# Third x tile's statistics ahead of a copy, x tile 4 started sooner, and the first drain ahead of the last attention sum

## The chip, the cores and the metric

The kernel runs on one Trainium2 chip with 8 cores. Every core runs the same program on one sequence of the batch. The metric is device time in microseconds (us) of the slowest core. The engines of a core are called PE (TensorE, matrix products), DVE (VectorE), ACT (ScalarE), POOL (GpSimd) and SP (SyncE, which only issues transfers here). DMA is the core's 16 transfer engines.

## The reference

For each of 8 sequences x (2048 rows of 1024):

```
n  = layernorm(x)
kv = n @ W.T ;  K, V = halves of kv
a  = softmax(causal(n @ K.T)) @ V
x  = x + (n + a)
m  = layernorm(x)
h  = gelu(up(rail(m)))          # 4 heads x 64 rails of width 16, each widened by 4: 16384 columns
y  = x + h @ w_cproj.T          # 16384 -> 1024
```

## The kernel before

Each core holds its whole sequence in on-chip memory as 16 tiles `x_t[:, q, :]` of 128 rows. Each engine has a program of its own, written out by hand; an engine works through its program strictly in order, and a semaphore wait stops everything behind it. Four stages follow each other.

**Values.** SP issues the 16 loads of x (line 183). POOL issues the 8 casting loads of the value weights `wv_bf`, one for each chunk c of 128 input columns (line 237). The loads of tiles 4, 5 and 6 wait on SP for chunks 2, 4 and 6 of `wv_bf`, and tiles 7 to 15 are issued right behind tile 6. For each tile q, DVE takes the statistics (`v_norm1`: lines 849, 850, 852), ACT turns them into scale and shift (lines 951 to 961) and writes the normalized tile into a slot of `xlroll` (line 970), PE transposes it (`t_norm_transpose`, line 460), DVE copies the transpose to `xl_fm` (`v_norm_out`, line 857), and PE multiplies (`t_values(qt, c0, c1)`, line 478, two matmuls for each chunk). While the weights come in, PE goes over the chunks with the first four tiles together. `t_busy` (line 488) issues small products of the identity whose result nobody reads. Tile 4's transpose waits for ACT's copy of the first finished values (`a_values_out`, line 990), and this copy stands behind tile 4's normalization in ACT's program. PE's transposes of tile 4 stand behind 42 matmuls (chunks 3 to 7 of the tiles 0 to 3, but for the last chunk of tiles 2 and 3).

**Keys and attention.** Keys (line 494), scores (line 535) and probabilities times values (line 561). DVE's `v_attend(q)` (lines 877, 881) divides the attention sum by the row sum and adds it to `x_t`, and `v_stats` takes the statistics of the second norm. ACT's `a_norm2(q)` makes them scale and shift (lines 1016 to 1022), POOL's `g_norm2(q)` writes the second normalized tile (line 303), and SP transposes it by DMA (line 200).

**Feed-forward.** `t_rails(R)` (line 585) makes the hidden columns, ACT's gelu (line 1030) writes them to `h`, and blocks of `h @ wcT` are made by a Strassen-like scheme of seven products for each step `pi` (P1 to P7, line 593), with sums `S1` to `S4` of halves of `h` made by DVE (lines 820 to 842) and differences of the weights (`T1` to `T4`) by POOL (line 320) and, for the first unit, DVE (lines 809, 813). DVE drains each product from PSUM into `x_t` or `U` (line 804, and 765 for the first `U`). The order of products is P1, P5, P7, P6, P3, P2, P4; P6 of a step waits for its first drain (of P1), and P2 for ACT's copy of `x_t` into PSUM (line 982), which waits for the same drain. ACT adds P2's result back (line 986).

**The transition** between the last two is where the second half of the change lies: DVE makes `T2` and `T4` when the weights `whi` have landed, attends tile 14, takes its statistics, makes the four S sums, attends tile 15 and only then drains. `a_table` (line 975) is a one-element call that brings in a function table of ACT ahead of its use.

## Time and profile before

| | |
|---|---|
| median of 3 runs | 1095.61 us (1094.46 to 1095.69) |
| profiled execution, its own time | 1095.29 us |
| its span, slowest core (core 2) | 1093.8 us |
| spans of the 8 cores | 1088.3 to 1093.8 us |
| PE busy | 1071.1 us, 98% of the span |
| DVE busy | 786.3 us, 72% |
| ACT busy | 476.2 us, 44% |
| POOL busy | 437.5 us, 40% |

Busy time is the sum of an engine's instructions on core 2; the span reaches from the first to the last instruction, and the execution's own time is 1.5 us more than the span of its slowest core. A wait names the engine or transfer whose result came last. Times at a row's start are us from the span's start.

### The profile page before, as it was taken

What the parts mean: (1) busy time and instruction counts of PE and PEld (TensorE: products, weight loads), DVE (VectorE), ACT (ScalarE), POOL (GpSimd) and SP (SyncE); (2) the same over time, 40 slices, a digit from 0 to 9 for tenths busy, and PEclk for the clock granted to TensorE, in tenths of its full rate; (3) what the DMA queues carried; (4) which work ended last, traced back from release to release, by engine and by line L of the source; (5) the groups of instructions that cost most, each with busy time, mean ns of one, the idle gap of its engine ahead of it and who ended that gap; (6) DMA issues with size and microseconds to landing.
All of it is one profiled execution on the core that took longest, in us unless ns stands there. A gap on an engine that the chain in (4) does not pass through costs nothing.

```text
span 1093.8 us, 17652 instructions; the slowest of 8 cores (1088.3 to 1093.8 us)
## 1 busy us (share of the span) xinstructions
PE 1071.1 (98%) x5337; PEld 475.0 (43%) x5444; DVE 786.3 (72%) x1212; ACT 476.2 (44%) x609; POOL 437.5 (40%) x461
## 2 busy tenths in 40 slices
PE   7999999998999999999999999999999999999998
PEld 5444444443444444444444444444444444444443
DVE  3740355448888778888777878787878878888787
ACT  3813332236444444444444444444444444444442
POOL 3420011134535361616262625343443526161655
PEclk9999999999999999999999999999999999999999
DMA  9934034383540404040504132231404050404034
GB/s 193 251 59 78 13 52 75 59 128 63 88 78 1 79 1 78 1 79 1 78 2 77 17 61 34 45 49 30 70 9 78 1 78 1 78 1 78 1 125 185
DMA packets 66200, 67.47 MB, mean 62 GB/s; under 512 B 42048, under 2 KB 42304, under 8 KB 65856
## 3 DMA queue, kind: packets, MB, share of 16 engines
q0 software_dynamic: 21024, 39.86, 23.4%
q1 hardware_dynamic: 45088, 26.48, 9.7%
q8 instruction: 50, 0.82, 0.3%
q14 instruction: 38, 0.31, 0.1%
HBM read 88.08 MB, written 8.39 MB: 88 GB/s over the span
## 4 chain that ended last, share of the span: by engine, by line
PE 91%; DMA 3%; issue 2%; DVE 2%; ACT 0%; POOL 0%; POOLq 0%; DVEq 0%; SPq 0%; ACTq 0%
PE PS L593 70%; PE PS L535 5%; PE PS L478 5%; PE PS L585 4%; PE PS L561 4%; PE PS L494 3%; DMA abB<-abp 2%; DMA whi<-wcT 1%; DMA x_t<-x 1%; PE PS L460 1%; DVE x_t L804 0%; DVE U L804 0%; ACT xlroll L970 0%; DVE bnst L849 0%; PE PS L548 0%
## 5 line engine op out<-in xcount | busy, mean ns | idle before, releaser
L804 DVE TENSOR_TENSOR x_t<-PS,x_t 128x512 f32<-128x512 f32 x638 | 437.7, 687 | 163.7 <-PE PS L593 161.4
L1030 ACT ACTIVATE h<-PS 128x2048 bf16<-128x2048 f32 x128 | 240.2, 1877 | 191.7 <-PE PS L585 191.7
L593 PE MATMUL PS<-T,h 128*128 128x512 bf16 x1012 | 260.6, 380 | 1.1 <-issue 1.0
L320 POOL TENSOR_TENSOR T<-wlo 128x512 bf16<-128x512 bf16 x64 | 72.0, 1152 | 292.1 <-DVE S L842 284.3
L320 POOL TENSOR_TENSOR T<-whi,T 128x512 bf16<-128x512 bf16 x120 | 139.0, 1190 | 56.3 <-DVE S L842 54.2
L986 ACT COPY x_t<-PS 128x512 f32<-128x512 f32 x128 | 74.6, 583 | 185.8 <-PE PS L593 185.8
L593 PEld LDWEIGHTS PS<-T,h 128*128 128x128 bf16 x1020 | 94.7, 98 | 119.8 <-issue 14.0
L593 PE MATMUL PS<-T,S 128*128 128x512 bf16 x500 | 129.8, 379 | 3.1 <-DVE x_t L804 2.3
L593 PE MATMUL PS<-whi,h 128*128 128x512 bf16 x495 | 130.3, 380 | 1.4 <-DVE U L804 0.6
L593 PE MATMUL PS<-whi,S 128*128 128x512 bf16 x501 | 129.8, 379 | 1.7 <-DVE x_t L804 0.9
L593 PE MATMUL PS<-wlo,h 128*128 128x512 bf16 x491 | 128.7, 379 | 1.1
L593 PE MATMUL PS<-wlo,S 128*128 128x512 bf16 x495 | 128.7, 379 | 0.7
L982 ACT COPY PS<-x_t 128x512 f32<-128x512 f32 x128 | 75.7, 591 | 78.1 <-DVE x_t L804 78.1
L804 DVE TENSOR_TENSOR U<-PS,U 128x512 f32<-128x512 f32 x120 | 81.5, 680 | 0.6 <-PE PS L593 0.6
L320 POOL TENSOR_TENSOR wlo<-whi,wlo 128x512 bf16<-128x512 bf16 x64 | 77.8, 1244 | 7.5 <-DMA whi<-wcT 5.2
L593 PEld LDWEIGHTS PS<-T,S 128*128 128x128 bf16 x512 | 49.8, 98 | 63.8 <-issue 4.3
L593 PEld LDWEIGHTS PS<-whi,S 128*128 128x128 bf16 x512 | 48.5, 97 | 64.8 <-issue 12.6
L593 PEld LDWEIGHTS PS<-wlo,h 128*128 128x128 bf16 x512 | 50.1, 98 | 60.4
L593 PEld LDWEIGHTS PS<-wlo,S 128*128 128x128 bf16 x508 | 49.6, 98 | 59.9 <-issue 0.2
L303 POOL TENSOR_SCALAR xlroll<-x_t,rstd,nmr 128x1024 bf16<-128x1024 f32 x15 | 18.8, 1256 | 132.1 <-ACT nmr L1022 132.1
L593 PEld LDWEIGHTS PS<-whi,h 128*128 128x128 bf16 x512 | 45.0, 98 | 59.7 <-issue 14.3
L309 POOL DMA_DIRECT2D wlo<-wcT x64 | 34.8, 556 | 66.8 <-PE PS L593 64.4
(88 smaller groups left out, 974.7 us busy)
## 6 DMA issues: line engine op xcount, KB each, us to landing
wlo<-wcT POOLq DMA_DIRECT2D x64, 256.0 KB, 7.6
whi<-wcT POOLq DMA_DIRECT2D x64, 256.0 KB, 10.9
x_t<-x SPq DMA_DIRECT2D x16, 512.0 KB, 9.6
y<-x_t SPq DMA_DIRECT2D x17, 256.0 KB, 2.3
y<-x_t SPq DMA_DIRECT2D x7, 512.0 KB, 2.7
wv_bf<-wvT POOLq DMA_DIRECT2D x8, 256.0 KB, 16.1
wk_bf<-wkT POOLq DMA_DIRECT2D x8, 256.0 KB, 6.8
abA<-abp POOLq DMA_DIRECT2D x1, 1024.0 KB, 11.4
```

What stands on the lines that cost most here:

```text
L309: e.dma_start(out=wlo[u % 2][:, i, :], in_=wc_h[zc * 128:(zc + 1) * 128, :]).then_inc(d_wlo[u % 2], 16)
L320: i = e.tensor_tensor(out=out[:, z, :], in0=a[:, z, :], in1=b[:, z, :], op=ALU.subtract)
L478: i = e.matmul(PS[:, po + eh * 512: po + eh * 512 + 512], xl_fm[:, c, qt * 128:(qt + 1) * 128], wv_bf[:, c, eh * 512:(eh + 1) * 512], star ...
L494: i = e.matmul(bank(bk + kbb), wk_bf[:, c, j * 128:(j + 1) * 128], xl_fm[:, c, t0:t0 + 512], start=(c == 0), stop=(c == NCH - 1))
L535: return e.matmul(PS[:, po:po + wdt], xl_fm[:, c, q * 128:(q + 1) * 128], kf[:, c, kb * 512:kb * 512 + wdt], start=(c == 0), stop=(c == NC ...
L561: i = e.matmul(bank(4 + 2 * (q % 2) + eh), PT_of(q)[:, kt, :], vt[:, kt, eh * 512:(eh + 1) * 512], start=(kt == 0), stop=(kt == q))
L585: i = e.matmul(bank(bk + zi).rearrange("p (s t) -> p s t", s=2), railw[r0:r0 + 32, cc, hh, :], rows[r0:r0 + 32], start=True, stop=True)
L593: i = e.matmul(bank(bk), A[:, z, j * 128:(j + 1) * 128], B[:, z, :], start=(first and z == 0), stop=(z == 3), skip_group_check=True)
L804: e.tensor_tensor(out=acc, in0=bank(bk), in1=acc, op=ALU.add).then_inc(v_cpe, 1)
L982: e.copy(out=bank(3), in_=x_t[:, pi % 8, 0:512]).then_inc(a_pre, 1)
L986: e.copy(out=x_t[:, pi % 8, 0:512], in_=bank(3)).then_inc(a_out, 1)
L1030: e.activation(out=h[Bk % 2][:, R % 2, :, :, :].rearrange("p z s t -> p z (s t)"), in_=bank(bk, 4).rearrange("p (z k) -> p z k", k=512), f ...
```

## The change

In the opening, DVE takes the statistics of tile 2 ahead of the copy of tile 1's transpose. PE makes chunk 1 of tiles 0 and 1 ahead of tile 2's transposes, and the 20 small products become 16 ahead of chunk 1 and 16 behind the transposes. SP issues the load of tile 4 when chunk 1 has landed, not chunk 2.

In the transition, DVE drains P1 of step 0 ahead of `v_attend(15)`; tile 14's statistics move from behind `v_attend(14)` to behind the copy of `U` in step 0; ACT makes tile 14's scale and shift together with tile 15's, in step 1, and two table calls fall away. Tile 14's second norm goes to a buffer of its own, `xl14`, so that POOL and `v_S2(1)` wait for other events.

```diff
--- before.py
+++ after.py
@@ -57,7 +57,7 @@
     chalf = sb("chalf", [128, 1], F32, 67392)
     cneg1 = sb("cneg1", [128, 1], F32, 67424)
     cone = sb("cone", [128, 1], F32, 67456)
-    warm = sb("warm", [128, 6], F32, 67488)
+    warm = sb("warm", [128, 4], F32, 67488)
     wk_bf = sb("wk_bf", [128, 8, 1024], BF16, 68096)
     wv_bf = sb("wv_bf", [128, 8, 1024], BF16, 84480)
 
@@ -77,6 +77,7 @@
 
 
     U = sb("U", [128, 8, 512], F32, 68096)
+    xl14 = sb("xl14", [128, 1024], BF16, 207360)
     xl15 = sb("xl15", [128, 1024], BF16, 209408)
     wlo = [sb("wlo0", [128, 4, 1024], BF16, 92672), sb("wlo1", [128, 4, 1024], BF16, 182784)]
     whi = [sb("whi0", [128, 4, 1024], BF16, 141824), sb("whi1", [128, 4, 1024], BF16, 190976)]
@@ -151,7 +152,7 @@
         return PT_last if q == 15 else PT_lo[q % 2] if q < 8 else PT_hi[q % 2]
 
     def xl2(q):
-        return xl15[:] if q == 15 else xlroll[:, q % 4, :]
+        return xl15[:] if q == 15 else xl14[:] if q == 14 else xlroll[:, q % 4, :]
 
     NP = 12
 
@@ -179,7 +180,7 @@
     def sync_program(e):
         for q in range(NT):
             if 4 <= q <= 6:
-                e.wait_ge(d_wv[2 * (q - 3)], 16)
+                e.wait_ge(d_wv[(1, 4, 6)[q - 4]], 16)
             e.dma_start(out=x_t[:, q, :], in_=x_h[q * 128:(q + 1) * 128, :]).then_inc(d_x[q], 16)
         for q in range(NP, NT):
             e.wait_ge(a_xl, q + 1)
@@ -298,8 +299,8 @@
         e.wait_ge(a_nm2, q + 1)
         if q >= 4:
             e.wait_ge(d_l2[q - 4], 16)
-        if q == 15:
-            e.wait_ge(p_pv, NT)
+        if q >= 14:
+            e.wait_ge(p_pv, 14)
         e.tensor_scalar(out=xl2(q), in0=x_t[:, q, :], scalar1=rstd[:, q:q + 1],
                         scalar2=nmr[:, q:q + 1], op0=ALU.mult, op1=ALU.add).then_inc(g_xl2, 1)
 
@@ -353,10 +354,11 @@
         t_norm_transpose(e, 1, 1)
         t_values(e, 0, 0, 1)
         t_values(e, 1, 0, 1)
-        t_busy(e, 20)
-        t_norm_transpose(e, 2, 0)
+        t_busy(e, 16)
         t_values(e, 0, 1, 2)
         t_values(e, 1, 1, 2)
+        t_norm_transpose(e, 2, 0)
+        t_busy(e, 16)
         t_values(e, 2, 0, 2)
         for qt in range(3):
             t_values(e, qt, 2, 3)
@@ -693,8 +695,8 @@
         v_norm1(e, 0)
         v_norm1(e, 1)
         v_norm_out(e, 0, 0)
+        v_norm1(e, 2)
         v_norm_out(e, 1, 1)
-        v_norm1(e, 2)
         v_norm1(e, 3)
         v_norm_out(e, 2, 0)
         v_norm_out(e, 3, 1)
@@ -732,7 +734,7 @@
                 v_T4(e)
             if 2 <= q <= NT:
                 v_attend(e, q - 2)
-            if 2 <= q <= NT:
+            if 2 <= q < NT:
                 e.wait_ge(v_x2, q - 1)
                 v_stats(e, q - 2, v_bn2, v_aggr2)
             if q == NT:
@@ -746,9 +748,9 @@
                 tt = pi % 8
                 if pi == 8 * NU - 1:
                     break
+                v_drain(e, pi, 1, 0, x_t[:, tt, 0:512])
                 if pi == 0:
                     v_attend(e, NT - 1)
-                v_drain(e, pi, 1, 0, x_t[:, tt, 0:512])
                 if 1 <= Bk < NB - 1 and j == 1:
                     v_S1(e, Bk + 1)
                 v_drain(e, pi, 2, 1, x_t[:, tt + 8, 512:1024])
@@ -769,6 +771,9 @@
                     v_S4(e, Bk + 1)
                 if Bk == 0 and j == 1:
                     v_S1(e, 1)
+                if pi == 0:
+                    e.wait_ge(v_x2, NT - 1)
+                    v_stats(e, NT - 2, v_bn2, v_aggr2)
                 v_drain(e, pi, 5, 1, x_t[:, tt, 512:1024])
                 if Bk == 0 and j == 1:
                     v_S2(e, 1)
@@ -829,7 +834,7 @@
         i = Bk % 2
         e.wait_ge(v_s1, Bk + 1)
         if Bk == 1:
-            e.wait_ge(d_l2[14], 16)
+            e.wait_ge(d_l2[10], 16)
         e.tensor_tensor(out=S2[i][:], in0=S1(i), in1=A11(i), op=ALU.subtract).then_inc(v_s2, 1)
 
     def v_S4(e, Bk):
@@ -920,9 +925,6 @@
         a_norm2(e, NT - 3)
         a_table(e, AF.Gelu, 2)
         a_gelu_out(e, 1, 0)
-        a_table(e, AF.Ln, 3)
-        a_norm2(e, NT - 2)
-        a_table(e, AF.Gelu, 4)
         for Bk in range(NB):
             if Bk == 0:
                 a_first_half(e, 0)
@@ -930,9 +932,10 @@
                 a_first_half_out(e, 0)
                 a_gelu_out(e, 3, 4)
                 a_first_half(e, 1)
+                a_norm2(e, NT - 2)
                 a_norm2(e, NT - 1)
                 a_first_half_out(e, 1)
-                a_table(e, AF.Gelu, 5)
+                a_table(e, AF.Gelu, 3)
                 continue
             if Bk < NB - 1:
                 a_gelu_out(e, 2 * Bk + 2, 4)
```

The next rows are VectorE's program from its second `v_norm1` on; `bnst` and `mv` hold statistics, `xl_fm` is the copy of a transpose, `PS` is PSUM. First before, then with the change.

```order
5 L849 BN_STATS bnst<-x_t 128x6
6 L850 BN_STATS bnst<-x_t 128x6
7 L852 BN_AGGR mv<-bnst 128x2
8 L857 COPY xl_fm<-PS 128x8x128 x2
9 L849 BN_STATS bnst<-x_t 128x6
10 L850 BN_STATS bnst<-x_t 128x6
11 L852 BN_AGGR mv<-bnst 128x2
```

```order
8 L862 COPY xl_fm<-PS 128x8x128
9 L854 BN_STATS bnst<-x_t 128x6
10 L855 BN_STATS bnst<-x_t 128x6
11 L857 BN_AGGR mv<-bnst 128x2
12 L862 COPY xl_fm<-PS 128x8x128
```

The second of the two copies (tile 1's) now stands behind tile 2's statistics.

TensorE's program at the same place: line 488 (490 after) are the small products, 460 (462) the transposes of a tile, 478 (480) the value products. First before, then with the change.

```order
4 L460 MATMUL PS<-eye,xlroll 128x128 x8
5 L478 MATMUL PS<-wv_bf,xl_fm 128x512 x4
6 L488 MATMUL PS<-eye 128x128 x20
7 L460 MATMUL PS<-eye,xlroll 128x128 x8
8 L478 MATMUL PS<-wv_bf,xl_fm 128x512 x14
9 L460 MATMUL PS<-eye,xlroll 128x128 x8
10 L478 MATMUL PS<-wv_bf,xl_fm 128x512 x42
```

```order
4 L462 MATMUL PS<-eye,xlroll 128x128 x8
5 L480 MATMUL PS<-wv_bf,xl_fm 128x512 x4
6 L490 MATMUL PS<-eye 128x128 x16
7 L480 MATMUL PS<-wv_bf,xl_fm 128x512 x4
8 L462 MATMUL PS<-eye,xlroll 128x128 x8
9 L490 MATMUL PS<-eye 128x128 x16
10 L480 MATMUL PS<-wv_bf,xl_fm 128x512 x10
11 L462 MATMUL PS<-eye,xlroll 128x128 x8
12 L480 MATMUL PS<-wv_bf,xl_fm 128x512 x42
```

Four of the fourteen value products moved ahead of tile 2's transposes.

VectorE's program in the transition, from `v_attend(14)` on: 877 and 881 (882, 886 after) are an attention sum, 820 to 842 (825 to 847) the S sums, 804 (809) drains, 765 (767) the copy to `U`, and 849 to 852 (854 to 857) statistics. First before, then with the change.

```order
169 L881 SCALAR_TENSOR_TENSOR x_t<-PS,rl,x_t 128x1024 [waits p_pv,g_t1,v_rl]
170 L849 BN_STATS bnst<-x_t 128x6 [waits v_x2]
172 L852 BN_AGGR mv<-bnst 128x2 [waits v_bn2]
173 L820 TENSOR_TENSOR S_0_97<-h_93 128x1024 [waits a_gelu]
176 L842 TENSOR_TENSOR S_0_99<-h_93,S_0_95 128x1024 [waits v_s2,d_l2_12]
177 L877 RECIPROCAL rl<-rsum 128x1 [waits a_exp]
178 L881 SCALAR_TENSOR_TENSOR x_t<-PS,rl,x_t 128x1024 [waits p_pv,g_t1,v_rl]
179 L804 TENSOR_TENSOR x_t<-PS,x_t 128x512 [waits p_cpz] x2
181 L765 COPY U<-PS 128x512 [waits p_cpz]
182 L804 TENSOR_TENSOR x_t<-PS,x_t 128x512 [waits p_cpz] x2
183 L849 BN_STATS bnst<-x_t 128x6 [waits v_x2]
```

```order
170 L886 SCALAR_TENSOR_TENSOR x_t<-PS,rl,x_t 128x1024 [waits p_pv,g_t1,v_rl]
171 L825 TENSOR_TENSOR S_0_98<-h_94 128x1024 [waits a_gelu]
174 L847 TENSOR_TENSOR S_0_100<-h_94,S_0_96 128x1024 [waits v_s2,d_l2_12]
175 L809 TENSOR_TENSOR x_t<-PS,x_t 128x512 [waits p_cpz]
176 L882 RECIPROCAL rl<-rsum 128x1 [waits a_exp]
177 L886 SCALAR_TENSOR_TENSOR x_t<-PS,rl,x_t 128x1024 [waits p_pv,g_t1,v_rl]
178 L809 TENSOR_TENSOR x_t<-PS,x_t 128x512 [waits p_cpz]
180 L767 COPY U<-PS 128x512 [waits p_cpz]
181 L854 BN_STATS bnst<-x_t 128x6 [waits v_x2]
184 L809 TENSOR_TENSOR x_t<-PS,x_t 128x512 [waits p_cpz] x2
185 L854 BN_STATS bnst<-x_t 128x6 [waits v_x2]
```

The statistics left the place ahead of the S sums and stand between the `U` copy and the next drain; one drain passed the last attention sum.

## Rows read from the trace of the kernel before

**Rows 1.** Cores: span and mean granted TensorE clock

```profile
core 2: 1093.8 us, clock 0.998
core 6: 1092.9 us, clock 1.000
```

**Rows 2.** Chain that ended last, opening, core 2: start, us, what

```profile
32.62 0.45 PE PS L460 x8
```

**Rows 3.** Timeline of core 2, opening: start, us, instruction

```profile
13.70 0.68 DVE L849 BATCH_NORM_STATS2 bnst<-x_t 128x6 f32<-128x512 f32 x1
...
17.95 1.01 PE L460 MATMUL PS<-eye,xlroll 128*128 128x128 bf16 x8 [2.31 <-ACT xlroll L970]
```

**Rows 4.** Windows of core 2; the last three numbers are granted clock, DMA share, GB/s

```profile
14.28:17.69 3.41, 1.36 (x22) 1.10 (x19) 2.29 (x6) 2.12 (x7) 0.00 (x0) 1.00 1.08 167
17.69:21.10 3.41, 3.15 (x14) 1.72 (x15) 0.69 (x1) 2.02 (x7) 2.17 (x2) 0.50 1.08 164
```

**Rows 5.** Line 183, stretch 1.95 to 2.1: load of x tile 2

```profile
DMA to landing us min/median/max: 9.6/9.6/9.6
```

**Rows 6.** Line 183, stretch 17 to 18.5: load of x tile 4

```profile
L183 SPq DMA_DIRECT2D x_t<-x x1: 328/328/328, 18.0 to 18.0; - x1
...
DMA to landing us min/median/max: 8.4/8.4/8.4
```

**Rows 7.** Line 237, stretch 2.45 to 2.9: chunk 1 of wv_bf, issued at 2.4

```profile
DMA to landing us min/median/max: 12.6/12.6/12.6
```

**Rows 8.** Line 237, stretch 5.5 to 6.1: chunks 6 and 7 of wv_bf

```profile
L237 POOL DMA_DIRECT2D wv_bf<-wvT x2: 580/584/588, 5.0 to 5.6; - x2
...
DMA to landing us min/median/max: 20.0/21.4/22.7
```

**Rows 9.** DMA queues, stretch 15.1 to 21: packets, MB, share of 16 engines

```profile
q0 software_dynamic: 532, 0.96, 107.3%
```

**Rows 10.** DMA queues, stretch 22.5 to 26

```profile
q1 hardware_dynamic: 180, 0.68, 59.6%
q0 software_dynamic: 125, 0.22, 43.7%
```

**Rows 11.** Waits of TensorE on core 6, 20 to 36: us in total, times, longest

```profile
PE PS L460 <- ACT vt L990: 1.2, 1, 1.2
```

**Rows 12.** Waits of TensorE on core 2, 246 to 262

```profile
PE PS L593 <- DVE x_t L804: 2.3, 1, 2.3
```

**Rows 13.** Waits of TensorE on core 0, 246 to 262

```profile
PE PS L593 <- DVE x_t L804: 0.3, 1, 0.3
```

**Rows 14.** Timeline of VectorE on core 2, transition

```profile
251.75 0.69 DVE L849 BATCH_NORM_STATS2 bnst<-x_t 128x6 f32<-128x512 f32 x1
...
253.26 0.71 DVE L820 TENSOR_TENSOR S<-h 128x1024 bf16<-128x1024 bf16 x1
254.08 1.50 DVE L826 TENSOR_TENSOR h<-h 128x1024 bf16<-128x1024 bf16 x1
...
257.98 0.15 DVE L877 RECIPROCAL rl<-rsum 128x1 f32<-128x1 f32 x1
...
259.44 1.28 DVE L804 TENSOR_TENSOR x_t<-PS,x_t 128x512 f32<-128x512 f32 x2
```

**Rows 15.** Timeline of TensorE on core 2, steps 0 to 2

```profile
255.46 1.03 PE L593 MATMUL PS<-wlo,h 128*128 128x512 bf16 x4
...
267.56 1.02 PE L593 MATMUL PS<-T,S 128*128 128x512 bf16 x4
...
276.48 1.04 PE L593 MATMUL PS<-whi,h 128*128 128x512 bf16 x4
```

**Rows 16.** Timeline of ScalarE on core 2, step 1 to step 2

```profile
270.37 0.20 ACT L1016 ACTIVATE tmpln<-mv 128x1 f32<-128x1 f32 x1
...
271.25 0.57 ACT L986 COPY x_t<-PS 128x512 f32<-128x512 f32 x1
...
275.00 0.59 ACT L982 COPY PS<-x_t 128x512 f32<-128x512 f32 x1
```

## The prediction

> **What bounds the kernel now.** The slowest core decides, so I started with the view of the cores: core 2 ends last, core 6 closely behind it [rows 1]. The page gives PE 98% of core 2's span, so time can only be had where PE waits or runs slowly. The chain of waits shows two such places that the change touches. The first is the opening, up to PE's transposes of x tile 4, which start at 32.62 [rows 2]. The second is the step from attention to feed-forward, where PE waits 2.3 us for a drain on core 2 [rows 12]. What follows either place is ordered by semaphores relative to PE, so a shift there should reach the end whole.
>
> In the opening one chain stands out: DVE begins tile 2's statistics at 13.70, behind tile 1's copy, and PE, which has waited 2.31 us, begins tile 2's transposes at 17.95, thus 4.25 us later [rows 3]. PE is busy for only 1.36 of the 3.41 us up to 17.69, and in the next 3.41 us the granted clock is 0.50, the lower of the two levels (1.2 GHz) [rows 4]. PE is busy for 3.15 us of that stretch, so the low clock costs 3.15/2 = 1.6 us.
>
> **The change part by part, opening.** Tile 2 lands at about 2.0 + 9.6 = 11.6 [rows 5]. DVE can begin its statistics there instead of at 13.70; with the same 4.25 us behind it, the transposes could begin at 15.9 instead of 17.95. Chunk 1 lands at 2.4 + 12.6 = 15.0 [rows 7], so its four products for tiles 0 and 1 (four such products take 1.03 us with the last one's tail [rows 15], some 0.9 start to start) fit between 15.1 and 16.0, where PE stood idle. Tile 2's transposes then begin at 16.0. Tile 1's copy gets behind 1.6 us of statistics and slips from about 13.1 to 13.3, which delays two products by 0.2 us in front of a wait for chunk 1 anyway: nothing. The 16 small products now stand behind the transposes. I estimate them at 1.0 us; they lie in the time in which DVE copies the transposes and PE could not go on.
>
> Before, from the start of tile 2's transposes to those of tile 4 it took 32.62 - 17.95 = 14.7 us [rows 2, 3], of which 1.6 were the low clock. Four products less (-0.9) and 16 small ones more (+1.0) leave 13.2. PE's own work would then reach tile 4's transposes at 16.0 + 13.2 = 29.2. I take the clock to stay high: between 14.3 and 17.7 PE would now be busy for some 2.6 us instead of 1.36.
>
> That is early enough to meet the weights. Chunk 7 lands at 5.6 + 22.7 = 28.3 [rows 8], and ten products (2.2 us) stand between its arrival and tile 4's transposes: not before 30.5. Starting tile 4 sooner shifts this. While the POOL queue q0 had the transfer engines to itself it took all of them; once x tiles flowed it fell to 43.7% against 59.6% for SP's q1 [rows 9, 10]. Tile 4 took 8.4 us from issue to landing [rows 6] and in the stretch up to 21 none of its data moved: q1 has no row there, though it was issued at 18.0. Issued at 15.0 it should flow from about 19 to 23.5, and chunks 4 and 5 wait for it. But then tile 5, gated by chunk 4, starts later too, and q0 gets the engines back in between. q0 loses the same half share for about as long, so I put chunk 7 between 27.4 and 29.2, middle 28.0. Tile 4's transposes then start at 28.0 + 2.2 = 30.2 (29.5 to 31.4), a gain of **2.4 us** (1.2 to 3.1).
>
> The DMA page of the Trainium skill ("DMA: Bandwidth & Descriptors", Queues, rings and completion order) says that each transfer engine takes turns between the queues that have work. It speaks against starting tile 4 sooner, since q0 would lose half of its share 3 us earlier. The trace agrees with the 44% in rows 10. By that rule alone, with no later start of tile 5 to make up for it, chunk 7 would land some 1.5 us late and the gain of the opening would be 0.9 us.
>
> Why start tile 4 sooner at all? On core 6 PE waited 1.2 us at tile 4's transposes for ACT's copy of the first values [rows 11], which stands behind tile 4's normalization on ACT. Had tile 4 stayed where it was, landing at 18.0 + 8.4 = 26.4, this wait would eat most of the opening's gain. Landing at 23.5 it is off the path. Queued behind tile 4 on SP are tiles 5 to 15; of these tile 5 is late next, and I see about half a microsecond of room for it.
>
> **Transition.** DVE's chain on core 2, from the end of attention sum 14: statistics 251.75 to 253.26 (1.51), then four S sums. The first took 0.71, the second 1.50 while POOL was at work on the same memory [rows 14]. Without the statistics, the first S sum begins at 251.7. POOL is busy there, so I price three of them at 1.50 and one at 0.71, with 0.1 between them 5.6 us in all: the drain of P1 begins at 257.3 instead of 259.44. The bounds are 256.5, where P1 itself ends (255.46 + 1.03 [rows 15]), and 258.2, with all four at 1.50.
>
> From there to P6 of step 1, DVE is the bound: the drains of P1, P2, P7, the `U` copy, the drains of P3 and P4 and the next drain of P1 are seven at 0.64, 4.5 us; attention sum 15 takes 259.44 - 257.98 = 1.5; two sets of statistics take 3.0; a pause between two drains 0.2. In all 9.2 us, so PE's P6 of step 1 begins at 266.5 instead of 267.56 [rows 15]: a gain of **1.0 us** (0.1 to 1.8). The 2.3 us wait of rows 12 thus doesn't vanish: 1.5 us of statistics are moved from ahead of it to where PE waits 0.65 us once more.
>
> On ACT, two table calls are gone where it waited anyway. The norm of tile 14 is now queued ahead of the addition of P2, next to tile 15's, and adds 271.25 - 270.37 = 0.9 us ahead of the copy at 275.00 on which P2 of step 2 waits [rows 16]. With PE 1.0 us ahead, P2 is due at 276.48 - 1.0 = 275.5 [rows 15], and the copy ends at 275.00 - 1.0 + 0.9 + 0.6 = 275.5. So the delay just fits; without that cover it would cost up to 0.9 us. POOL normalizes tile 14 some 15 us later and then tile 15, so unit 1's weights are issued about as late as before; they have long to go. The second norm's new buffer and the waits changed with it cost nothing, as they name events long past.
>
> On core 0 PE waits only 0.3 us in place of 2.3 [rows 13]. Here P1 bounds the first drain and the 9.2 us chain from it ends later than before: I expect a loss of 0.4 us on such cores. They end well ahead of core 2.
>
> The sum for core 2: 2.4 + 1.0 = 3.4 us off its span of 1093.8, that is 1090.4. The profiled execution took 1095.29 us, 0.3 below the median of the runs shown; its time would be 1091.9 and the median **1092.2 us**.
>
> **Rivals.**
> *The opening gives little.* Chunk 7 lands near 30, or PE, idle until chunk 1, still gets the lower clock for a stretch of 3.4 us (1.6 us, partly hidden behind chunk 7). For it: q0 loses its share sooner [rows 10]. Against it: PE's idle time in the stretch shrinks to under 1 us, and core 6, with much the same pauses as core 2, has a mean clock of 1.000 [rows 1], so the fall is a near thing already. Gain 0.4 there and 0.9 in the transition: 1094.3.
> *The moved rows cancel in the transition.* S sums at 1.50 each, ACT's extra norm uncovered: 0 there, 2.4 in the opening: 1093.2.
> *Both go better.* Chunk 7 at 27.4, S sums at 0.71: 3.1 + 1.8 = 4.9, less what core 6 keeps: 1090.9.
> *Slower.* Chunk 7 is starved until tile 4 and tile 5 have both passed. No gain in the opening is left once it lands after 30.4, and the kernel is slower than before by 2.2 us once it lands beyond 30.4 + 1.0 + 2.2 = 33.6. Halving q0's share for the whole of tiles 4 and 5, with nothing given back, makes 3 or 4 us: 28.3 + 4 = 32.3 is still short, at 34.5 the time would be 1098.7. The rows speak against it, since q1's share in rows 10 is only 16 points above q0's.
> *It does nothing:* PE's waits are replaced one for one, 1095.6. The free time of DVE before 13.70 speaks against it.
>
> **How the numbers follow.** Forecast 0.54; opening gives little 0.16; transition cancels 0.10; better 0.10; slower 0.06; nothing 0.04. About 0.2% (2.2 us, 1093.4) is what a measurement of this kernel can tell from no change. Faster: nearly all of the forecast (0.50), better (0.10), half of "cancels" (0.06): 0.66. Slower 0.08, as a part of "does nothing" and of "little" could fall there. The same: 0.26. The low end of the range is the better case less half a microsecond, 1090.4, the high end the case of a weak opening plus 0.3, 1094.6; beyond them lie the slower case, most of "nothing" and a little of the better one.
>
> **What would show it.** In the changed kernel's trace: DVE's third pair of statistics starts at 11.7 and tile 2's transposes at 16.0; no stretch of clock 0.50 between 14 and 25; tile 4's load issued at 15.0; its transposes at 30.2; a wait of PE for the last chunk of weights of up to 1 us. In the transition, shifted by 2.4: the wait ahead of P6 of step 0 gone, a new one near 0.65 us ahead of P6 of step 1, and the distance from P1 of step 0 to P6 of step 1 down from 12.1 to 11.1. Wrong would be the prediction if chunk 7 landed after 30, if the clock fell anew, or if another core, with the weights for feed-forward late, ended last without having gained.

## The result, and the profile after

The median of the changed kernel is 1091.78 us (1091.63 to 1092.81, 7 runs), beside 1095.65 us for the kernel before on the same chip. All medians here and below leave out the executions in which the cores of a die show a lower granted clock and a time some per cent longer (one of seven of the kernel before, at 1139.3 us). The ratio is 0.9968, interval [0.9958, 0.9977]: faster by 0.32%. Forecast were 1092.2 us and a span of 1090.4; the span of the profiled execution is 1090.2. Most line numbers are 2 to 5 higher than before (the transposes are L462, values L480, drains L809, P products L595).

The view of the cores, with the slowest, the core that was slowest before [rows 1] and core 5:

```profile
core 1: 1090.2 us, clock 1.000
core 2: 1087.8 us, clock 1.000
core 5: 1089.8 us, clock 1.000
```

All eight clocks are 1.000. Core 2 gained 6.0 us and is now the third of the eight to finish; core 1 is the slowest. So the end must be read on other cores than the one forecast. I take the opening on core 2 first, where the rows of before are.

DVE in the opening of core 2 (start, us, instruction, idle time before it):

```profile
11.26 0.69 DVE L854 BATCH_NORM_STATS2 bnst<-x_t 128x6 f32<-128x512 f32 x1 [1.01 <-DMA x_t<-x]
```

PE in the same opening:

```profile
15.77 0.61 PE L462 MATMUL PS<-eye,xlroll 128*128 128x128 bf16 x8
...
27.59 2.32 PE L480 MATMUL PS<-wv_bf,xl_fm 128*128 128x512 bf16 x10 [0.59 <-DMA wv_bf<-wvT]
29.74 0.61 PE L462 MATMUL PS<-eye,xlroll 128*128 128x128 bf16 x8
```

The two windows of [rows 4] on the same core (the third number from the end is the granted clock):

```profile
14.28:17.69 3.41, 3.36 (x45) 2.57 (x42) 2.09 (x4) 2.61 (x7) 1.20 (x1) 1.00 1.09 156
17.69:21.10 3.41, 3.41 (x24) 1.80 (x22) 0.69 (x1) 0.50 (x1) 1.20 (x1) 1.00 0.98 212
```

The statistics of tile 2 start when it lands, its transposes at 15.77 instead of 17.95 [rows 3], and PE is busy for 3.36 of 3.41 us where it was busy for 1.36. The second window, at 0.50 before, has the full clock (2.4 GHz). PE reaches tile 4's transposes at 29.74, with one short wait for the last chunk of weights.

The loads of tile 4, then of chunks 6 and 7 of `wv_bf`, on core 2 (first and last issue, and time from issue to landing):

```profile
L184 SPq DMA_DIRECT2D x_t<-x x1: 328/328/328, 14.3 to 14.3; - x1
...
DMA to landing us min/median/max: 8.9/8.9/8.9
L238 POOL DMA_DIRECT2D wv_bf<-wvT x2: 593/598/602, 5.0 to 5.5; - x2
...
DMA to landing us min/median/max: 20.0/20.9/21.9
```

Tile 4 lands at 23.2, chunk 7 at 27.4, 0.8 us sooner than in [rows 8] although tile 4 started 3.7 us sooner. On core 1 it lands at 28.3, 0.2 us later than before. Over the eight cores tile 4 starts 2.1 us sooner in the mean (15.1 against 17.2), and chunk 7 lands at 27.7 in the mean, before and now: it moved with the core, not with the change. Queues on core 2 from 22 to 24 (packets, MB, share of 16 engines), before:

```profile
q0 software_dynamic: 90, 0.17, 51.3%
q1 hardware_dynamic: 78, 0.32, 51.2%
```

Now:

```profile
q0 software_dynamic: 176, 0.32, 102.5%
q1 hardware_dynamic: 12, 0.02, 7.4%
```

Tile 4 is nearly through and tile 5 has not begun to flow, so the weights have the engines almost to themselves.

On core 1 the stage of the values holds something new. DVE there (start, us, instruction):

```profile
50.50 0.69 DVE L854 BATCH_NORM_STATS2 bnst<-x_t 128x6 f32<-128x512 f32 x1 [1.65 <-DMA x_t<-x]
...
52.01 0.67 DVE L862 COPY xl_fm<-PS 128x1024 bf16<-128x1024 bf16 x1
```

PE on core 1 at that place:

```profile
52.94 1.24 PE L480 MATMUL PS<-wv_bf,xl_fm 128*128 128x512 bf16 x5 [1.03 <-DVE xl_fm L862]
```

DVE waits 1.65 us for x tile 13; behind the statistics of tile 13 stands the copy of tile 9, for which PE waits 1.03 us. On core 1 tile 13 landed at 43.6 before and lands at 50.4 now, since the loads of the key weights, which follow tile 4's pass on POOL, are issued from 29.8 instead of 31.1 and share the transfer engines with it; experiments 3 and 8 test this.

The transition is read on core 5, since there `T2` waits for `whi` as on core 2 before. VectorE:

```profile
245.31 1.23 DVE L814 TENSOR_TENSOR T<-whi,T 128x2048 bf16<-128x2048 bf16 x1 [3.59 <-DMA whi<-wcT]
...
250.01 1.29 DVE L825 TENSOR_TENSOR S<-h 128x1024 bf16<-128x1024 bf16 x1
251.41 1.45 DVE L831 TENSOR_TENSOR h<-h 128x1024 bf16<-128x1024 bf16 x1
252.97 1.50 DVE L838 TENSOR_TENSOR S<-h 128x1024 bf16<-128x1024 bf16 x1
254.64 0.69 DVE L847 TENSOR_TENSOR S<-h,S 128x1024 bf16<-128x1024 bf16 x1 [0.17 <-DVE S L838]
255.25 0.68 DVE L809 TENSOR_TENSOR x_t<-PS,x_t 128x512 f32<-128x512 f32 x1
```

TensorE (P1 and P6 of step 0, P6 of step 1, the hidden columns of step 2, P2 of step 2):

```profile
253.85 1.03 PE L595 MATMUL PS<-wlo,h 128*128 128x512 bf16 x4
...
256.44 1.03 PE L595 MATMUL PS<-T,S 128*128 128x512 bf16 x4
...
264.38 1.02 PE L595 MATMUL PS<-T,S 128*128 128x512 bf16 x4 [0.26 <-DVE x_t L809]
...
268.79 0.39 PE L587 MATMUL PS<-xl_fm,abA 32*128 32x512 bf16 x4
...
273.27 1.02 PE L595 MATMUL PS<-whi,h 128*128 128x512 bf16 x4
```

ScalarE, the copies that answer to [rows 16]:

```profile
268.69 0.56 ACT L989 COPY x_t<-PS 128x512 f32<-128x512 f32 x1
...
272.44 0.59 ACT L985 COPY PS<-x_t 128x512 f32<-128x512 f32 x1
```

The first drain comes 1.40 us behind the start of P1, before 3.98 [rows 14, 15]. The wait ahead of P6 of step 0 is gone, the one ahead of P6 of step 1 is 0.26 us, and P1 to that P6 takes 264.38 - 253.85 = 10.53 us, before 12.10 [rows 15]. ACT's copy ends at 273.03, P2 starts at 273.27, 0.46 us behind the start of the hidden columns ahead of it (272.81), before 0.33.

The slowest core of before against the two slowest of now, by starts on TensorE's timelines:

| stretch | before, core 2 | after, core 1 | after, core 5 |
|---|---|---|---|
| start to tile 4's transposes | 32.46 | 30.59 (-1.87) | 29.89 (-2.57) |
| to the first key product | 46.38 | 47.41 (+1.03) | 46.23 (-0.15) |
| to P1 of step 0 | 176.62 | 176.21 (-0.41) | 177.73 (+1.11) |
| to the hidden columns of step 2 | 16.50 | 14.67 (-1.83) | 14.94 (-1.56) |
| to the end | 821.84 | 821.32 (-0.52) | 821.01 (-0.83) |
| sum | 1093.8 | 1090.2 (-3.6) | 1089.8 (-4.0) |

The 1.11 us of core 5 are for the most part waits for two transfers in the attention, 2.0 us together against 1.0 us (0.4 and 0.6) on core 2 before (TensorE, 78 to 238, then 236 to 262):

```profile
PE PS L550 <- DMA abB<-abp: 0.8, 1, 0.8
...
PE PS L563 <- DMA PT_last<-P_hi: 1.2, 1, 1.2
```

### The profile page after: what moved, and what is told of

It is laid out like the page before. It is cut to its first block, busy times and chain, and to the rows that moved or that the text cites. A ratio compares the mean times of both kernels' runs of the same rounds, so it can differ in the third digit from the quotient of the medians.

```text
span 1090.2 us, 17780 instructions; the slowest of 8 cores (1087.2 to 1090.2 us)
## 1 busy us (share of the span) xinstructions
PE 1075.9 (99%) x5456; PEld 473.7 (43%) x5456; DVE 784.8 (72%) x1212; ACT 474.1 (43%) x605; POOL 438.7 (40%) x461
## 3 DMA queue, kind: packets, MB, share of 16 engines
q1 hardware_dynamic: 45088, 26.48, 10.1%
## 4 chain that ended last, share of the span: by engine, by line
PE 92%; DMA 5%; DVE 1%; issue 1%; POOL 0%; SPq 0%; POOLq 0%; DVEq 0%; ACT 0%; ACTq 0%
PE PS L595 71%; PE PS L537 5%; PE PS L496 5%; PE PS L563 4%; PE PS L587 4%; PE PS L480 2%; DMA wv_bf<-wvT 2%; DMA x_t<-x 2%; DMA PT_last<-P_hi 1%; SPq L184 0%; DVE x_t L809 0%; POOL wv_bf L238 0%; DVE negmax L877 0%; DVE bnst L854 0%; DVE bnst L855 0%
## 5 line engine op out<-in xcount | busy, mean ns | idle before, releaser
L809 DVE TENSOR_TENSOR x_t<-PS,x_t 128x512 f32<-128x512 f32 x638 | 437.2, 686 | 164.5 <-PE PS L595 162.0
L595 PE MATMUL PS<-T,h 128*128 128x512 bf16 x1020 | 262.4, 380 | 0.0
L595 PEld LDWEIGHTS PS<-T,h 128*128 128x128 bf16 x1020 | 94.7, 98 | 119.8 <-issue 14.2
L595 PE MATMUL PS<-whi,S 128*128 128x512 bf16 x512 | 131.3, 379 | 1.0 <-DVE x_t L809 0.9
L595 PE MATMUL PS<-whi,h 128*128 128x512 bf16 x512 | 132.0, 380 | 0.1
L595 PE MATMUL PS<-T,S 128*128 128x512 bf16 x512 | 131.4, 379 | 0.3 <-DVE x_t L809 0.2
L595 PE MATMUL PS<-wlo,h 128*128 128x512 bf16 x512 | 131.4, 379 | 0.0
L595 PE MATMUL PS<-wlo,S 128*128 128x512 bf16 x508 | 130.4, 379 | 0.0
L809 DVE TENSOR_TENSOR U<-PS,U 128x512 f32<-128x512 f32 x120 | 81.4, 679 | 0.6 <-PE PS L595 0.6
L595 PEld LDWEIGHTS PS<-T,S 128*128 128x128 bf16 x512 | 49.9, 98 | 61.4 <-issue 1.7
L595 PEld LDWEIGHTS PS<-whi,S 128*128 128x128 bf16 x512 | 48.5, 97 | 64.5 <-issue 12.2
L595 PEld LDWEIGHTS PS<-wlo,h 128*128 128x128 bf16 x512 | 50.1, 98 | 60.4
L595 PEld LDWEIGHTS PS<-wlo,S 128*128 128x128 bf16 x508 | 49.6, 98 | 59.9 <-issue 0.2
L595 PEld LDWEIGHTS PS<-whi,h 128*128 128x128 bf16 x512 | 45.0, 98 | 59.8 <-issue 14.2
L304 POOL TENSOR_SCALAR xlroll<-x_t,rstd,nmr 128x1024 bf16<-128x1024 f32 x14 | 17.2, 1226 | 131.5 <-ACT nmr L1025 131.5
## 6 DMA issues: line engine op xcount, KB each, us to landing
wv_bf<-wvT POOLq DMA_DIRECT2D x8, 256.0 KB, 15.9
```

Of the source, the lines that this page charges most:

```text
L595: i = e.matmul(bank(bk), A[:, z, j * 128:(j + 1) * 128], B[:, z, :], start=(first and z == 0), stop=(z == 3), skip_group_check=True)
L809: e.tensor_tensor(out=acc, in0=bank(bk), in1=acc, op=ALU.add).then_inc(v_cpe, 1)
```

## The experiments

Each kernel was timed in 5 rounds beside the kernel before, and the ratio is to that one. Experiments 1 to 4 ran on one chip, 5 to 8 on a second and 9 to 12 on a third. Two measures are taken from the traces of all eight cores: V, from tile 4's transposes to the last product of the values (46.0 to 46.2 us on every core before), and D, from P1 of step 0 to the hidden columns of step 2. They come from one execution of each kernel.

**1. The opening alone.** The edits to `tensor_program`, `vector_program` and the gate of tile 4; the transition as before.

```diff
+        t_values(e, 0, 1, 2)
+        t_values(e, 1, 1, 2)
         t_norm_transpose(e, 2, 0)
...
+        v_norm1(e, 2)
         v_norm_out(e, 1, 1)
```

> Only the opening's edits (order of tile 2's statistics, chunk 1 ahead of tile 2's transposes, small products split, tile 4 gated by chunk 1); the transition is that of the kernel before. My theory (both halves count, the opening more): tile 4's transposes start near 30.0 as in the changed kernel, the low clock is gone, and the time is 2.0 to 2.6 us below before, about 1093.3. In the transition PE still waits up to 2.3 us ahead of P6 of step 0 on the cores whose weights whi are late. Rival (the gain of the change is all in the opening, since DVE's work is only moved in the transition): 1091.8, equal to the changed kernel. Rival (the opening's gain is eaten by x tiles that arrive late): 1095.

Measured 1094.50 us, ratio 0.9989 [0.998, 0.9998]. Tile 4's transposes come at 29.6 to 30.8, as in the whole change. What is lost is in the transition: on cores 1, 4 and 7, which are late with `whi`, the old wait ahead of P6 of step 0 is still there, and on two of them the clock falls behind it. Waits of TensorE on core 4, 244 to 264 (us in total, times, longest):

```profile
PE PS L594 <- DVE x_t L805: 2.4, 1, 2.4
```

Windows of core 4 there:

```profile
256.20:259.60 3.40, 0.95 (x5) 0.30 (x5) 3.12 (x6) 0.59 (x1) 0.00 (x0) 1.00 0.43 81
259.60:263.00 3.40, 3.40 (x12) 0.93 (x11) 1.35 (x2) 1.73 (x1) 0.00 (x0) 0.50 0.00 0
```

After a stretch with PE busy for 0.95 of 3.40 us, the next has clock 0.50 (1.2 GHz), with PE busy throughout: 3.40/2 = 1.7 us more. The wait is the one of before [rows 12]; that it also drew a low clock is new.

**2. The transition alone.** The other half of the change.

```diff
+                v_drain(e, pi, 1, 0, x_t[:, tt, 0:512])
                 if pi == 0:
                     v_attend(e, NT - 1)
-                v_drain(e, pi, 1, 0, x_t[:, tt, 0:512])
```

> Only the transition's edits; the opening is that of the kernel before. My theory: the distance from P1 of step 0 to step 2 shrinks from 16.5 us to about 15 us on cores with late whi and stays at 14.6 on the others; the slowest core gains about 1.0 to 1.5 us: 1094.4. Rival (all in the opening): 1095.7, as before. Rival (all in the transition): 1092.

Measured 1093.64 us, ratio 0.9984 [0.9976, 0.9993]. D is 14.7 to 15.0 on all eight cores (before 14.4 to 16.5). In the opening each core's mean clock is 0.998, one stretch of 3.4 us at half clock, and tile 4's transposes come at 31.5 to 32.7. Core 2 (the second window holds part of the stretch):

```profile
14.28:17.69 3.41, 1.16 (x21) 0.98 (x18) 2.09 (x5) 2.23 (x8) 0.00 (x0) 1.00 1.13 169
17.69:21.10 3.41, 3.35 (x17) 1.49 (x18) 0.69 (x1) 1.91 (x5) 2.37 (x2) 0.68 1.04 157
```

The halves are worth 0.11% and 0.16%, together 0.27% beside 0.32% for the whole: additive within the intervals. The two intervals overlap, so neither is shown to be the larger half; the forecast of 2.4 for the opening and 1.0 for the transition is not borne out by them.

**3. The late gate.** The changed kernel with tile 4 released by chunk 2, as before.

```diff
-                e.wait_ge(d_wv[(1, 4, 6)[q - 4]], 16)
+                e.wait_ge(d_wv[2 * (q - 3)], 16)
```

> The changed kernel, but tile 4's load waits for chunk 2 as before. My theory: tile 4 lands near 26, ACT's copy of the first values stands behind its normalization, and PE waits about 1 us at tile 4's transposes, which start near 31.2 instead of 30.0: time 0.8 to 1.2 us above the changed kernel, 1092.8. Chunk 7 lands sooner or at the same time (27.5 to 28.3). Rival (chunk 7 is the limit, and starting tile 4 sooner delays it): tile 4's transposes start at the same time or sooner, 1091.5.

Measured 1092.65 us, ratio 0.9975 [0.9966, 0.9985]. Tile 4's transposes come at 30.7 to 31.7 against 29.7 to 30.6, and V is 46.0 on all cores. Core 1, waits of TensorE from 20 to 84:

```profile
PE PS L462 <- ACT vt L993: 1.0, 1, 1.0
PE PS L480 <- DMA wv_bf<-wvT: 0.6, 1, 0.6
```

The 1.0 us is core 6's wait of [rows 11], which the early gate removes. So the gate gives about 1.2 us at tile 4 (means of 31.2 and 30.0) and takes up to 1.2 us of it back on a core whose x tiles come late. In the time, 0.9 us, the intervals overlap. Chunk 7 lands at 27.7 in the mean here too.

**4. No small products behind the transposes.** The changed kernel without the second `t_busy(e, 16)`.

```diff
         t_norm_transpose(e, 2, 0)
-        t_busy(e, 16)
```

> The changed kernel without the 16 small products behind tile 2's transposes. My theory: PE idles some 0.5 us more while DVE copies, the granted clock stays at its higher level on most cores since chunk 1's products fill the earlier gap, and tile 4's transposes start at the same time, bounded by chunk 7: 1091.8. Rival (the small products hold the clock up): the clock falls to 0.50 in a stretch between 14 and 24 on some cores, tile 4's transposes come up to 1.5 us later there, 1092.8.

Measured 1099.25 us (1092.57 to 1102.40), ratio 1.0027 [1.0009, 1.0044]: slower than before, though two of the twelve executions took under 1093 us. The loss is not in the opening, whose tile 4 comes at 29.7 to 30.4 on seven cores. Waits of TensorE on core 2, 262 to 300:

```profile
PE PS L586 <- DMA xl_fm<-xl: 6.4, 1, 6.4
```

With the low clock behind it, it makes 6.6 of the 11.3 us by which core 2 is behind the same core of the changed kernel; another 4.2 are lost in the values, as in 6 below. The 6.4 us wait lies 250 us behind the edit. SP issues the transposes of tiles 14 and 15 one after the other, and the second lands 17.2 us after its issue on core 2, 14.7 on core 4, 12.4 on core 3 and 11.5 on core 7, but 6.2 to 6.8 on the other four. Both cores for 1.57 us from the first packet of tile 14's transpose, queues with packets, MB and share of 16 engines; core 2:

```profile
q1 hardware_dynamic: 502, 0.13, 159.9%
q8 instruction: 1, 0.02, 6.2%
```

Core 5:

```profile
q1 hardware_dynamic: 1056, 0.26, 85.1%
```

On core 2 one packet of code (16 KB) runs among the packets of the transpose, whose longest takes 1.7 us instead of 0.1, and half as many get through. Tile 14's transpose ends late, and tile 15's then shares the engines with the weight loads. Core 2 behind it (stretch, and the last three numbers clock, DMA share, GB/s):

```profile
286.90:290.30 3.40, 0.00 (x0) 0.00 (x0) 0.00 (x0) 0.00 (x0) 3.40 (x4) 0.50 0.94 168
290.30:293.70 3.40, 3.19 (x11) 1.13 (x12) 0.65 (x1) 2.37 (x2) 2.47 (x3) 0.50 0.02 4
```

On the four cores with late landings such a packet runs among the packets of tile 14's transpose, which takes 4.4 to 5.0 us there instead of 3.1. It does so on core 0 as well, but there the transpose takes 3.5 us and tile 15's is not late; on the other three cores the packet is over before. So the meeting alone is not enough, and how late tile 14's transpose ends seems to decide. That taking 16 products away moved the packet there is my reading, which the next kernel tests.

**5. The same number of small products, all ahead.** As 4, with `t_busy(e, 80)` in place of `t_busy(e, 64)` at the start.

```diff
-        t_busy(e, 64)
+        t_busy(e, 80)
...
-        t_busy(e, 16)
```

> As the run without the 16 small products behind tile 2's transposes (1099.3), but with 16 more in TensorE's first block (80 instead of 64), so that TensorE's program is as long as that of the changed kernel and its later instructions stand at the same places. Theory (a packet of the instruction queue fell on the transfer of tile 14's transpose, because TensorE's program was 32 instructions shorter and its fetches came some 3 us later against the work): no such coincidence here, tile 15's transpose lands 6 to 7 us after its issue instead of 11 to 17, time 1091.5 to 1092.8. Rival (the small products are needed behind the transposes, since the granted clock falls without them): 1094 or more, with stretches of clock 0.50 on most cores in the opening.

Measured 1094.20 us, ratio 0.9985 [0.9975, 0.9994]. Tile 15's transpose lands 6.0 to 8.4 us after its issue on all cores: with the old number of instructions the accident is gone, and the code packet is over before the transpose on all eight. V reaches 47.8, D is 14.7 to 15.0, and one core has a low clock at 14.2. So the 6.4 us of 4 had nothing to do with what the 16 products are for. But the time is 2.4 us above the changed kernel's, outside the 1091.5 to 1092.8 expected: tile 4's transposes come at 30.2 to 31.1, 0.7 us later in the mean, and V is longer. How much of that is due to the products' place is not shown; the low clock on most cores, which the rival expected, did not come.

**6. Opening, and the drain ahead alone.** Statistics and norms of tile 14 stay where they were.

> The opening's edits and, of the transition's, only the drain of P1 ahead of attention sum 15; tile 14's statistics and norm stay where they were. My theory: the first drain begins some 0.6 us later than in the changed kernel on cores whose whi lands late, but DVE's chain behind it is 1.5 us shorter, so TensorE's P6 of step 1 comes up to 0.5 us sooner; 1091.3 to 1091.9, the same as the changed kernel or slightly below. Rival (moving the statistics and the norm is what gives the gain of the transition): about 1093.3.

Measured 1094.34 us, ratio 0.9986 [0.9976, 0.9995]. D is 14.43 on all cores here, the cores being early with `whi`, and yet the time is poor. Core 2 in the stage of the values, waits of TensorE:

```profile
PE PS L479 <- DVE xl_fm L858: 3.9, 2, 2.1
```

VectorE on core 2, 36 to 85:

```profile
DVE bnst L850 <- DMA x_t<-x: 5.6, 6, 1.8
```

Windows of core 2 there:

```profile
52.90:56.30 3.40, 1.28 (x7) 0.42 (x5) 2.96 (x5) 1.19 (x7) 1.93 (x3) 1.00 1.05 237
56.30:59.70 3.40, 3.40 (x15) 1.71 (x14) 1.85 (x5) 2.15 (x2) 2.13 (x2) 0.51 1.39 178
```

V is 51.9 on core 2, 50.2 on core 6, 48.1 on core 0. This is the +1.03 of the table above, grown: copies behind statistics of tiles that are late, and then a low clock. The opening's code is that of the changed kernel, so the changed kernel should be exposed to it as well; none of its seven executions took over 1092.81 us.

**7. Opening, and the moved statistics and norms without the drain ahead.**

> The opening's edits and, of the transition's, only the moved statistics and norms of tile 14; attention sum 15 stays ahead of the first drain. My theory: on cores with late whi the first drain begins at most 0.1 us sooner than with the drain edit alone, and the 1.5 us of statistics come back behind it: TensorE waits about 1 us ahead of P6 of step 0 and again ahead of P5 and P6 of step 1; 1092.5 to 1093. Rival (it is the moved statistics that count): 1091.8, as the changed kernel.

Measured 1093.48 us, ratio 0.9975 [0.9966, 0.9985]. D is 14.14 on early cores, 15.4 on two late ones (5 and 7); V is 50.3 on core 2 and 49.9 on core 0.

**8. Key weights later.** The changed kernel with their eight loads beside tiles 8 to 15 instead of 4 to 11.

```diff
-            if 4 <= q < 4 + NCH:
-                c = q - 4
+            if 8 <= q < 8 + NCH:
+                c = q - 8
```

> The changed kernel with the loads of the key weights issued four tiles later (at tiles 8 to 15 instead of 4 to 11). In the changed kernel's trace the slowest core waits 1.0 us for the copy of a transpose which stands behind the statistics of tile 13, and x tile 13 landed at 50.4, 7 us later than in the kernel before. Theory (the key weights, issued 2 to 3 us sooner than before, share the transfer engines with x tiles 9 to 15 and make them late): x tile 13 lands before 47, the wait is gone, values end at 76.0 on every core instead of up to 77.8, time 0.4 to 1.0 us below the changed kernel, 1091.1. Rival (the x tiles are late because tile 5 and 6 start later): no change in the wait, 1091.8.

Measured 1095.62 us, ratio 0.9999 [0.9989, 1.0009]. Tile 13 lands at 41 to 45 instead of 46 to 50, so the key weights are what delays the x tiles. The time is not the 1091.1 expected: core 1 now waits elsewhere (TensorE, 50 to 85):

```profile
PE PS L480 <- DMA xl_fm<-xlroll: 3.3, 3, 2.6
```

The DMA transposes of tiles 12 to 15 meet the moved loads, a stretch at the low clock follows at 69.9, and V is 51.5.

**9. Copy 9 ahead of statistics 13.** The changed kernel with two of DVE's steps exchanged.

```diff
-        v_norm1(e, 13)
         v_norm_out(e, 9, 1)
+        v_norm1(e, 13)
```

> The changed kernel with one pair of VectorE's steps exchanged in the values stage: the copy of tile 9's transposes (v_norm_out 9) ahead of the statistics of tile 13 (v_norm1 13). Theory (order): in the changed kernel VectorE waits up to 1.7 us for x tile 13, and tile 9's copy, which TensorE needs, is behind that wait. With the copy ahead the wait for x tile 13 may stay, but TensorE's 1.0 us wait at about 53 us is gone on the core where it was, the values products end 46.0 us after tile 4's transposes on at least 6 of 8 cores, and the time is 0 to 0.8 us below the changed kernel's 1091.8: 1091.4. Rival (bytes): the x tiles are late as such, since the key weights share the queues with them; the next tile's step (statistics of 14 ahead of the copy of 10) then stalls TensorE by as much, and the time stays at 1091.8 within 0.4.

Measured 1092.35 us, ratio 0.997 [0.9958, 0.9983]. V is 46.3 on five cores, 0.3 more than the changed kernel's best, and 47.2 at most (core 4, where PE again waits 1.0 us for a copy). The wait moved; the time did not improve, against the 1091.4 expected.

**10 to 12. Three combinations.** 10 has the late gate and the drain ahead alone; 11 the whole opening, the drain ahead alone and the exchange of 9; 12 is 11 with the key weights two tiles later.

> Opening order of the changed kernel with the old release of x tile 4 (chunk 2), and of the transition's edits the drain ahead of the last attention sum alone. Theory: the old release keeps x tiles 9 to 13 early enough (values end 46.0 us after tile 4's transposes, which come at 30.7 to 31.7), and the drain alone gives the whole of the transition's gain and more, since ScalarE's second norm and tile 14's transpose stay where they were: distance from the first products of the key chain to the second transposes of the third step 14.4 us on all cores, against 14.7 to 15.0 in the changed kernel. Then the time is 1091.9, as the changed kernel's or up to 0.5 below. Rival: the drain alone leaves the late weight half and late last P tile in charge on some cores, which gives 1093.5, the 1.2 to 1.5 us of the two transition versions measured by themselves.

Measured 1093.61 us, ratio 0.9982 [0.9973, 0.9991]. V is 46.0 everywhere, but D is 15.6 to 15.9 on three cores. Core 5, waits of TensorE, 244 to 264:

```profile
PE PS L562 <- DMA PT_last<-P_hi: 1.1, 1, 1.1
PE PS L586 <- DVE x_t L882: 0.6, 1, 0.6
PE PS L594 <- DVE x_t L805: 0.6, 1, 0.6
```

> The whole opening of the change, of the transition's edits the drain ahead alone, and the copy of tile 9 ahead of the statistics of tile 13. The kernel with opening and drain alone took 1094.6, its loss being 3 to 5 us in the values stage on three cores, where the x tiles came late. Theory (order of VectorE): with the copy ahead no core loses over 1 us there, and the time is 1091.0, below the changed kernel's. Rival (bytes): x tiles 9 to 12 come late too, and the copies of tiles 5 to 8 stand behind their statistics, so cores with late tiles lose as before and the time is 1093.5 to 1094.6.

Measured 1092.38 us, ratio 0.997 [0.9958, 0.9982]. V is 46.9 at most, though tile 13 landed as late as 51.3. D is 15.7 to 15.9 on three cores.

> As the kernel before it (whole opening, drain ahead alone, copy of tile 9 ahead of the statistics of tile 13), and the eight loads of the key weights issued two tiles later (beside tiles 6 to 13 instead of 4 to 11). Theory (bytes): the x tiles and the key weights share the queues; four tiles later the x tiles 13 came at 42 to 45 us instead of 48 to 50, but the transposes of tiles 12 to 15 by DMA then came late. Two tiles later both are in time: x tile 13 at 45 to 48, no wait of TensorE over 0.5 us in the values stage on any core, time 1091.0. Rival (no place is free): the key weights two tiles later already delay the transposes of tiles 12 to 15 by a microsecond or more on some core, and the time is 1092.5 to 1095.

Measured 1092.80 us, ratio 0.9975 [0.9964, 0.9987]. Tile 13 lands at 41 to 46; core 5 waits 0.9 us for a DMA transpose, V 47.6 there. None of the three beats the changed kernel, against 1091.9, 1091.0 and 1091.0 us expected. Their intervals overlap with its own, so they are not shown to be worse either.

The transition edits compared, by D (on late cores DVE starts `T2`, for which it needs `whi`, 8.5 to 8.8 us ahead of P1 of step 0, as core 2 before; on all others 10.1 or more):

| version | early cores | late cores |
|---|---|---|
| transition as before (before and 1) | 14.1 to 14.9 | 16.4 to 18.2 |
| drain ahead alone (6, 10, 11, 12) | 14.4 | 15.6 to 15.9 |
| statistics and norms alone (7) | 14.1 | 15.4 |
| both (the change, 2 to 5, 8, 9) | 14.7 | 14.8 to 15.0 |

## Why the prediction came out as it did

**The opening up to tile 4: right.** Forecast were statistics at 11.7, tile 2's transposes at 16.0, no low clock from 14 to 25, chunk 7 at 28.0 and tile 4 at 30.2. Core 2 shows 11.26, 15.77, clock 1.00, 27.4 and 29.74; over the eight cores tile 4's transposes start at 29.7 to 30.6. Tile 4's load was issued at 14.3 and took 8.9 us, near the forecast 15.0 and landing at 23.5. Experiment 2, with the old opening, has the low clock on every core and tile 4's transposes at 31.5 to 32.7. The text took 32.62 for the start before, from the chain of waits; on TensorE's timeline it is 32.46, so its 2.4 is 2.3 there, beside 2.72 measured. The other cores gained from 0.9 us (core 0, which had no low clock before) to 3.1 (core 1, which had two such stretches).

**The queues' turns: right result, one wrong premise.** Chunk 7 was forecast at 28.0 and landed at 27.4 on core 2, and at 27.7 in the mean over the cores with the early gate, with the late one and before alike. The weights did lose their share sooner (chunk 5 lands 1.2 us later in the mean) and did get the engines back between tiles 4 and 5, as the 22 to 24 us rows show. But "tile 5, gated by chunk 4, starts later too" was wrong: it is issued at 20.0 in the mean, before at 20.1. It is tile 4 that moved away from it; before, the two flowed one behind the other. By the rule of the Trainium skill ("DMA: Bandwidth & Descriptors", Queues, rings and completion order) that a transfer engine takes turns between the queues with work, taken alone, the text had chunk 7 1.5 us later. The shares of 51.3% and 51.2% while both queues have work agree with the rule; the unchanged landing shows that the turns changed the order of the transfers and not the time by which the weights were in.

**What follows tile 4: the step that failed.** "What follows either place is ordered by semaphores relative to PE, so a shift there should reach the end whole", and for tile 5 and what is queued behind it the text saw "about half a microsecond of room". Tile 5 was indeed in time. Tiles 9 to 15 were not considered: the key weights move forward with tile 4 and delay them, and DVE's statistics ahead of a copy pass that on to PE, 1.03 us on core 1 here and up to 5.9 with the low clock in experiment 6. Of the term 2.4 the slowest core kept 1.87 - 1.03 = 0.84. Experiments 3 (V 46.0 with the late gate) and 8 (earlier x tiles with later key weights) show this contention: V exceeded 46.2 on 21 of 48 cores in the versions with the early gate and DVE's order of the change (the change, 1 and 4 to 7), and on none of 32 with the late gate (before, 2, 3 and 10). That the order on DVE matters is supported, not proven: V exceeded 48.0 on 7 of those 48 cores, and on none of 24 in 9, 11 and 12, which could still be chance. Six of the seven lie on one chip and all of the 24 on another, and in 12 the x tiles are early anyway. How late the x tiles land changes from run to run too.

**The transition: mechanism right, its term mis-sized.** The term of 1.0 measured 1.57 on a core as late as core 2 was (core 5: 12.10 - 10.53). DVE remained the bound, as the working had it, and from the first drain to P6 of step 1 it took 9.13 us where 9.2 was worked out. The error lies ahead of that: the four S sums took 5.24 us and not 5.6 (1.29, 1.45, 1.50 and 0.69 with the pauses), and the first drain came 1.40 us behind P1 instead of 1.84. The wait ahead of P6 of step 1, forecast near 0.65, is 0.26. The loss forecast for early cores was 0.4 and is 0.1 (core 0: D 14.67 after 14.55); the six such cores before had 14.4 to 14.9, all five now have 14.7. The extra norm on ACT was forecast to be just covered, and is but for some 0.1 us: P2 starts 0.25 us behind the end of the copy on every core, where it had started 0.9 behind it, and on core 5 it comes 0.46 us behind the hidden columns ahead of it instead of 0.33.

**Which core decides.** The text named "another core, with the weights for feed-forward late" as what could go wrong. Such cores there are in every version but 6: three now (3, 5 and 7), two before. They did gain, because both edits of the transition together hold D to 15.0 there; either alone gives 15.4 to 15.9. What remains on them is the wait for `PT_last`. Which cores are late differs from run to run. I did not try to remove this wait.

**The sum.** 1092.2 was forecast and 1091.78 measured, by another split than the 2.4 + 1.0 of the text. On core 1 the two places give 0.84 + 1.83, and 0.93 comes from stretches that the change doesn't touch. (Its 1.83 holds more than the change does for it: D was 14.9 before on a core with `whi` as early.) On core 5 they give 2.72 + 1.56, and other waits take 0.28 net. So the total is closer than its terms.

## What to carry to other kernels

When a transfer is started sooner, list every transfer whose issue is tied to its completion, and ask which of them will now run beside what the next stage needs: here the key weights, which delay the x tiles up to tile 13. From what experiments 9 and 11 support, an engine that runs in order should not have work for a tile that may be late ahead of a copy that the bottleneck waits for. When parts of an edit are tried singly, look at every core, since two parts that each help only some cores can be worth more together.

## What was not expected of the hardware

With one 16 KB packet of code among the packets of a DMA transpose, its longest packet took 1.7 us instead of 0.1, and the next transpose took 17.2 us instead of 6.2 (experiment 4, core 2; 11.5 to 14.7 us on three others, and no delay on a fifth). The page's row of queue q8 has 50 such packets in 0.82 MB, 16.4 KB each. The Trainium skill ("Runtime: NRT & Kernel Launch", Instruction fetch mechanics) has code refilled in blocks of 16 KB and calls the cost mostly hidden: the size agrees with the row, the cost did not stay hidden, 6.4 us of wait on the bottleneck, if the reading in experiment 4 is right. The kernel without the 16 products took 0.4% longer than experiment 5, which has them elsewhere, and the greater part of the slowest core's loss lay at a place 250 us away.

Waits of 2.1 and 2.4 us in the middle of the kernel (experiments 6 and 1) were each followed by a stretch of 3.4 us at half clock, which adds 1.7 us; a wait of 2.3 us before the change [rows 12], at the place of experiment 1's, was not. Over the traces of all fourteen kernels TensorE has twelve waits of 2.1 to 2.6 us behind 40 us, and eight of them were followed by such a stretch. So a wait's price is its length, and often nearly twice that.
